# A graph layer's gather with three banks for row sums, three heads in one bank of key-value sums, and edge data kept in step order

## The chip, the cores and the metric

One core of a Trainium2 chip. The metric is the time of one execution on the device, in microseconds; lower is better.

## The reference

```python
# x [6250, 256]; src, dst: 200000 edges, sorted by dst
xn = layernorm(x)
def gat_layer(x, W, a_l, a_r, b, src, dst, n):
    z = (x @ W).reshape(n, heads, d)
    e = leaky(einsum(z, a_l)[src] + einsum(z, a_r)[dst])
    ex = exp(e - segment_max(e, dst)[dst])
    alpha = ex / segment_sum(ex, dst)[dst]
    return segment_sum(z[src] * alpha[:, :, None], dst) + b
gnn = gat_layer(relu(gat_layer(xn, W1, ..., heads=2)), W2, ..., heads=1)
# mix, 8 heads of 32: q, k, v from xn; qn, kn normalised; v1 = [1, v] / N
kv_mod = einsum('ni,nj,ne->ije', kn, kn, v1)      # the key-value sums
y = 0.5 * einsum('ni,nj,ije->ne', qn, qn, kv_mod) + c1 * qn @ (kn.T @ v1) + c2 * sum(v1)
x = x + gnn + proj(y[1:] / y[0])
x = x + sum over 8 experts of softmax_weight * three_layer_mlp(layernorm(x))
```

## The kernel before

The edges, padded, lie in 1,664 tiles of 128. A step is one tile of edges that adds to one block of 128 nodes; a tile that reaches over a block's edge is used in two steps, which makes 1,612 steps for 1,563 tiles. A first stage normalises x, projects z = xn W1, and finds for each step its tile and its block. For each of the two layers, a stage then picks the logits of all edges by one-hot matmuls (units of 16 tiles, 64 matmuls each), a stage of scans on VectorE makes the softmax weights, and a gather stage runs the steps: GpSimd gathers 128 rows of z, ScalarE scales them, TensorE multiplies with a one-hot matrix into a PSUM bank, VectorE adds the bank to the block's accumulator. The first gather also makes keys, values and key-value sums of one block per round of 32 steps, the second also applies them to the queries. The sums of the rows use two banks in turn, the key-value sums four banks, two heads in each. Between softmax and gather the weights are stored in tile order and gathered again in step order. The experts come last.

Of the kernel before, what the change touches and what calls it, by code (L numbers as in the profile page):

```python
# [5 lines left out]
ALU = mybir.AluOpType  # L6
ACT = mybir.ActivationFunctionType
F32 = mybir.dt.float32
# [28 lines left out]
UNITS = (ET + UA - 1) // UA  # L37
# [123 lines left out]
def first_stage(nc, sb, pb, sem, gated, ident, iota, acc, st, elr, ztab, qtab, xtab, mix, keep, D, T, bias, x, src, dst, W1, al1, ar1, b1, b2,  # L161
# [3 lines left out]
    with ctx:  # L165
# [13 lines left out]
        si, sf, zero, hi = T["src_of"], T["dst_of"], T["same"], T["starts"]  # L179
        both = T["ex"][:, :, :].rearrange("p e h -> p (e h)")  # L180
# [3 lines left out]
        ends = t("e_ends", [1, 2])  # L184
        tile_i, ends_i, ends_f = t("e_ti", [P, JT], I32), t("e_lasti", [P, 5, JT], I32), t("e_lastf", [P, 4, JT])
        below = [t(f"e_below{n}", [P, JT, P], BF16) for n in range(2)]
        inside = [t(f"e_inside{n}", [P, JT, (NT, JT)[n]], BF16) for n in range(2)]
        past = [t(f"e_past{n}", [P, JT, (NT, JT)[n]], BF16) for n in range(2)]
        ones_b = t("e_ones", [P, P], BF16)
        step_i, step_f = t("e_si", [P, JT], I32), t("e_sf", [P, JT])  # L190
        before, less = t("e_before", [P, NT]), t("e_less", [P, NT])
        equal, pos = t("e_equal", [P, NT]), t("e_pos", [P, NT])
        bf = t("e_b", [P, JT])
        brow_i = t("e_bri", [JT, P], I32)
        NE, NG = 4, 10
        GE = [t(f"e_g{n}", [P, 2, P]) for n in range(NE)]
# [3 lines left out]
        pt, pp = pb("e_pt", [P, P], ctx), pb("e_pp", [P, 2, P], ctx)  # L200
# [5 lines left out]
        (s_pad, s_ld, s_dw, s_dz, s_b, s_dve, s_io, s_k, s_kz, s_cmp, s_cnt, s_tiles, s_bt, s_br, s_l, s_m, s_r, s_u) = [  # L206
            sem("e_" + n) for n in (
                "pad", "loaded", "edges_stored", "rest_stored", "windowed", "dve", "iota", "edges_ready", "rest_ready", "compared", "counted",
                "tiles_known", "block_T", "brow", "local", "rowT", "rowT_copied", "rows_used")]
        s_ge = [sem(f"e_rows{n}") for n in range(NE)]  # L210
# [11 lines left out]
        with nc.Block() as block:  # L222
            @block.gpsimd
            def _(pool):
# [5 lines left out]
                pool.iota(step_i[:, :], pattern=[[P, JT]], base=0, channel_multiplier=1).then_inc(s_io, 1)  # L230
# [28 lines left out]
                pool.wait_ge(s_dw, 5 * 16)  # L259
# [6 lines left out]
                for j in range(JT):  # L266
                    if j >= NE:
                        pool.wait_ge(s_m, j - NE + 1)
                    off = bass.IndirectOffsetOnAxis(ap=T["tile_of"][:, j:j + 1], axis=0)
                    for a, name in enumerate(("src", "dst")):  # L270
                        pool.indirect_dma_start(GE[j % NE][:, a, :], None, D[name].rearrange("(t e) -> t e", e=P),
                                                off).then_inc(s_ge[j % NE], 16)

            @block.sync
            def _(sp):
# [25 lines left out]
                sp.wait_ge(s_dw, 5 * 16)  # L301
                w = D["window"]
                sp.dma_start(dx[:, :], bass.AP(w.tensor, 0, [[COLS, P], [1, COLS + 2]])).then_inc(s_b, 16)
                sp.wait_ge(s_kz, 1)
                sp.dma_start(D["src_lo"].rearrange("(p c) -> p c", c=COLS), wb[:, 0, :]).then_inc(s_dz, 16)
                for n in range(2):
                    sp.dma_start(D["far"][n].rearrange("(p c) -> p c", c=COLS), wb[:, n + 1, :]).then_inc(s_dz, 16)
                sp.dma_start(D["er1"].rearrange("(p c) h -> p (c h)", c=COLS), zero[:, :]).then_inc(s_dz, 16)
                for h in range(2):
                    half = D["er2"][h * P * COLS // 2:(h + 1) * P * COLS // 2, :]  # L310
                    sp.dma_start(half.rearrange("(p c) h -> p (c h)", c=COLS // 2), zero[:, :]).then_inc(s_dz, 16)
# [9 lines left out]
                sp.wait_ge(s_br, 1)  # L321
                sp.dma_start(D["block_of"].rearrange("(p c) -> p c", c=P), brow_i[:, :]).then_inc(s_b, 16)
                sp.wait_ge(s_b, 32)
                sp.dma_start(T["block_of"][:, :], D["block_of"].rearrange("(a c) -> a c", a=1)).then_inc(s_b, 16)
                sp.wait_ge(s_b, 48)
                sp.wait_ge(s_dz, 6 * 16)
# [5 lines left out]
            def _(dve):  # L332
# [18 lines left out]

                dve.wait_ge(s_io, 5)
                dve.wait_ge(s_id, 4)
                dve.wait_ge(s_ld, 64)
                ch.link(dve.tensor_copy(ends_i[:, 4, :], di[:, P - 1:COLS:P]))
                ch.inc(dve.tensor_scalar(ends_i[:, 0, :], ends_i[:, 4, :], P - 1, None, ALU.bitwise_and))
                ch.link(dve.tensor_scalar(ends_i[:, 1, :], ends_i[:, 4, :], 7, None, ALU.arith_shift_right))
                ch.link(dve.tensor_tensor(ends_i[:, 4, :], ends_i[:, 1, :], tile_i[:, :], ALU.add))
                ch.inc(dve.tensor_scalar(ends_i[:, 2, :], ends_i[:, 4, :], P - 1, None, ALU.bitwise_and))
                ch.link(dve.tensor_scalar(ends_i[:, 3, :], ends_i[:, 4, :], 7, None, ALU.arith_shift_right))  # L360
                ch.link(dve.tensor_copy(ends_f[:, :, :], ends_i[:, 0:4, :]))
                ch.inc(dve.memset(ones_b[:, :], 1.0))
                for n, width in ((0, NT), (1, JT)):
                    ch.inc(dve.tensor_tensor(below[n][:, :, :], spread(iota[:, :], JT, P), bcast(ends_f[:, 2 * n, :], P), ALU.is_gt))
                    ch.inc(dve.tensor_tensor(inside[n][:, :, :], spread(iota[:, :], JT, width), bcast(ends_f[:, 2 * n + 1, :], width), ALU.is_equal))
                    ch.inc(dve.tensor_tensor(past[n][:, :, :], spread(iota[:, :], JT, width), bcast(ends_f[:, 2 * n + 1, :], width), ALU.is_gt))
# [4 lines left out]
                ch.inc(dve.tensor_copy(step_f[:, :], step_i[:, :]))  # L371
                ch.inc(dve.memset(ends[:, 0:1], -1.0))
                ch.inc(dve.memset(ends[:, 1:2], 2.0e6))
                ch.inc(dve.tensor_copy(T["first_dst"][:, :], di[:, 0:1]))
# [11 lines left out]
                ch.link(dve.tensor_scalar(bf[:, :], bf[:, :], 0.0, float(NT - 1), ALU.max, ALU.min))  # L386
                dve.sem_inc(s_tiles, 1)
# [12 lines left out]
                ch.link(dve.tensor_scalar(wi[:, :], si[:, :], P - 1, None, ALU.bitwise_and))  # L400
                shifts(1, 0, K)
                ch.inc(dve.tensor_copy(wb[:, 0, :], wi[:, :]))
                ch.inc(dve.memset(zero[:, :], 0.0))
                ch.link(dve.tensor_scalar(si[:, :], si[:, :], 7, None, ALU.arith_shift_right))
                ch.link(dve.tensor_copy(hi[:, :], si[:, :]))
                ch.link(dve.tensor_scalar(hi[:, :], hi[:, :], float(MID), None, ALU.subtract))
                ch.inc(dve.tensor_copy(wb[:, 1, :], hi[:, :]))
                ch.link(dve.scalar_tensor_tensor(out=wb[:, 2, :], in0=hi[:, :], scalar=1.0, in1=hi[:, :], op0=ALU.add, op1=ALU.mult))
                dve.sem_inc(s_kz, 1)
# [4 lines left out]
                norms(K, NT)  # L414
                shifts(2, K, NT)

# [7 lines left out]
                for g in range(NT // NG):  # L424
                    cut = slice(g * NG, g * NG + NG)
                    dve.wait_ge(s_gr[g % 2], 16 * NG * (g // 2 + 1))
                    for op, to in ((ALU.is_lt, less), (ALU.is_equal, equal)):
# [5 lines left out]
                                                 op0=ALU.mult, op1=ALU.add))  # L433
                ch.link(dve.tensor_tensor(pos[:, :], pos[:, :], equal[:, :], ALU.add))
                ch.link(dve.tensor_copy(T["first_edge"][:, :], pos[:, :]))

                dve.wait_ge(s_b, 16)
                ch.inc(dve.tensor_tensor(T["same"][:, :], dx[:, 0:COLS], dx[:, 1:1 + COLS], ALU.is_equal))
                for a, b, c in ((T["starts"], 0, 1), (T["ends"], 2, 1)):
                    ch.link(dve.tensor_tensor(a[:, :], dx[:, b:b + COLS], dx[:, c:c + COLS], ALU.not_equal))  # L440
                    ch.link(dve.tensor_scalar(a[:, :], a[:, :], -BIG, None, ALU.mult))
                for a, n in ((T["starts"], 0), (T["ends"], 1)):
                    ch.link(dve.tensor_reduce(T["chain"][:, n:n + 1], a[:, :], AX_X, ALU.add))
                dve.wait_ge(s_bt, 1)
                ch.link(dve.tensor_copy(brow_i[:, :], pt[0:JT, :]))
                dve.sem_inc(s_br, 1)
# [10 lines left out]
            def _(pe):  # L457
# [27 lines left out]
                with pe.Fori(0, PAIRS - 1) as i:  # L485
                    for u in range(2):
                        turn(i * 2 + (u + 1), 1 - u)
                        project(i * 2 + u, u)
# [1423 lines left out]
```

## Time and profile before

| | |
|---|---|
| time, median of three | 6482.27 us (6482.05 to 6482.45) |
| the profiled execution | 6481.61 us, span 6479.6 us, mean granted TensorE clock 0.922 |
| busy shares of the span | TensorE 80%, VectorE 57%, ScalarE 41%, GpSimd 51% |
| 0 to 215 us, about | first stage |
| 225 to 525 us, about | logits of layer one; 1,099 matmuls in each 50 us, TensorE busy 49.93 |
| 700 to 1000 us | first gather: TensorE busy 238.93 of 300, VectorE 196.28, ScalarE 139.47, GpSimd 212.96, granted clock 0.92 |
| second gather, GpSimd over the whole | 1,616 gathers, busy 1531.6 us, idle ahead of them 485.9 us, 428.2 of it between issues |
| 5200 to 6479 us | the experts, TensorE busy 1186.44 |

Busy counts an engine's executing instructions alone. "Idle before" is the time an engine stood still ahead of a group of instructions, and after the arrow stands what ended it; "issue" is time in which it waited for nothing that the profile shows. Two passes per f32 matmul are two records.

### The profile page before, as it was taken

How to read it: one execution, taken by the hardware profiler on the slowest of the kernel's cores; microseconds unless marked ns; L12 is line 12 of the kernel's file. 1: busy time of each engine (PE TensorE's matmuls, PEld its weight loads, DVE VectorE, ACT ScalarE, POOL GpSimd, SP SyncE). 2: the span in 40 equal slices, each digit the busy share in tenths (PEclk: the TensorE clock that was granted, in tenths of full speed). 3: DMA queues.
4: the chain of work that ended last, by engine and by line, in shares of the span. 5: the costliest groups of instructions: out<-in, count | busy, mean ns of one | idle time of the engine just before them, and what ended most of it. 6: DMA issues, size and time to landing. Idle time of an engine off the chain costs nothing. (4 is left out here: it accounts for less than half of the span.)

```text
span 6479.6 us, 139542 instructions
## 1 busy us (share of the span) xinstructions
PE 5192.4 (80%) x32853; PEld 3578.8 (55%) x32853; DVE 3683.6 (57%) x7448; ACT 2666.7 (41%) x6829; POOL 3327.4 (51%) x3578
## 2 busy tenths in 40 slices
PE   4693778877887787766678888888888859999999
PEld 3692333333333333336556566656666628888888
DVE  5686666666666666657766656556566562222222
ACT  4000444444444444431045555555555523333333
POOL 4401677777777777733077777777777740000000
PEclk8795899999999999988889999999999969999999
DMA  6551333333333333326533333333333340000000
GB/s 214 127 183 58 99 105 101 102 104 104 101 103 104 103 101 104 104 71 183 174 110 114 114 114 114 114 114 114 114 114 115 114 143 5 5 6 6 5 6 6
DMA packets 292582, 631.35 MB, mean 97 GB/s; under 512 B 80902, under 2 KB 159505, under 8 KB 292410
## 3 DMA queue, kind: packets, MB, share of 16 engines
q0 software_dynamic: 162080, 431.46, 23.6%
q1 hardware_dynamic: 116410, 195.02, 9.1%
q10 hardware_dynamic: 14048, 4.37, 0.6%
q8 instruction: 18, 0.29, 0.0%
q14 instruction: 26, 0.21, 0.0%
HBM read 582.31 MB, written 48.27 MB: 97 GB/s over the span
## 5 line engine op out<-in xcount | busy, mean ns | idle before, releaser
L879 POOL DMA_INDIRECT g_row<-ztab,g_idx x1616 | 1540.8, 953 | 512.5 <-issue 484.9
L879 POOL DMA_INDIRECT w_row<-ztab,w_idx x1616 | 1531.6, 948 | 485.9 <-issue 428.2
L1013 PE MATMUL g_ps<-g_scaled,g_onehot 128*128 128x258 f32 x3232 | 1116.8, 449 | 455.3 <-DVE acc L1106 304.6
L1338 PE MATMUL w_ps<-w_scaled,w_onehot 128*128 128x257 f32 x3232 | 1123.0, 440 | 350.4 <-ACT w_scaled L1270 234.3
L1013 PEld LDWEIGHTS g_ps<-g_scaled,g_onehot 128*128 128x128 f32 x3232 | 564.4, 205 | 1188.6 <-ACT g_scaled L967 594.9
L1270 ACT ACTIVATE w_scaled<-w_row,ex 128x256 f32<-128x256 f32 x1616 | 813.2, 508 | 871.5 <-DMA w_row<-ztab,w_idx 863.9
L1414 DVE TENSOR_TENSOR acc<-acc,w_ps 128x257 f32 x1616 | 682.2, 422 | 764.8 <-PE w_ps L1338 689.7
L1106 DVE TENSOR_TENSOR acc<-acc,g_ps 128x258 f32 x1616 | 683.9, 423 | 717.7 <-PE g_ps L1013 516.3
L967 ACT ACTIVATE g_scaled<-g_row,ex 128x128 f32<-128x128 f32 x3232 | 986.4, 389 | 190.7 <-DMA g_row<-ztab,g_idx 108.7
L1338 PEld LDWEIGHTS w_ps<-w_scaled,w_onehot 128*128 128x128 f32 x3232 | 527.6, 202 | 679.6 <-ACT w_scaled L1270 543.6
L1710 DVE SCALAR_TENSOR_TENSOR acc<-f_pY,f_wt,acc 128x256 f32 (+1 forms) x400 | 175.4, 480 | 842.8 <-PE f_pY L1845 842.8
L1773 ACT ACTIVATE f_h<-f_pH,f_add,f_mul 128x256 f32<-128x256 f32 x800 | 407.8, 560 | 561.2 <-PE f_pH L1824 561.2
L1023 PE MATMUL g_pK<-g_KF,g_vpad 128*97 128x512 f32 (+1 forms) x800 | 483.0, 691 | 2.9 <-DVE g_KF L158 2.9
L1325 PEld LDWEIGHTS w_qY<-KVS,w_QT 128*128 128x128 f32 x3136 | 394.8, 191 | 29.4 <-ACT w_QT L1290 18.0
L1325 PE MATMUL w_qY<-KVS,w_QT 128*128 128x33 f32 x3136 | 386.5, 268 | 0.0
L1824 PE MATMUL f_pH<-f_h,f_w 128*128 128x256 f32 x1600 | 381.8, 381 | 0.6
L1824 PE MATMUL f_pH<-f_xT,f_w 128*128 128x256 f32 x1600 | 379.9, 380 | 0.9 <-ACT f_xT L1779 0.9
L1845 PE MATMUL f_pY<-f_wo,f_h 128*128 128x256 f32 x1600 | 380.5, 381 | 0.0
L1824 PEld LDWEIGHTS f_pH<-f_xT,f_w 128*128 128x128 f32 x1600 | 304.9, 191 | 42.9 <-issue 1.3
L1845 PEld LDWEIGHTS f_pY<-f_wo,f_h 128*128 128x128 f32 x1600 | 300.0, 190 | 47.1 <-issue 8.3
L1824 PEld LDWEIGHTS f_pH<-f_h,f_w 128*128 128x128 f32 x1600 | 300.1, 190 | 45.7 <-issue 6.9
L1311 PE MATMUL w_qT<-ident,w_QF 128*128 128x128 f32 x1764 | 283.8, 286 | 12.2 <-DVE w_QF L158 11.6
(418 smaller groups left out, 6380.2 us busy)
## 6 DMA issues: line engine op xcount, KB each, us to landing
l_loa<-src_lo_d SPq DMA_DIRECT2D x98, 512.0 KB
l_lob<-src_lo_d SPq DMA_DIRECT2D x98, 512.0 KB
g_row<-ztab,g_idx POOLq DMA_INDIRECT x1616
w_row<-ztab,w_idx POOLq DMA_INDIRECT x1616
xtab<-acc SPq DMA_DIRECT2D x1, 6400.0 KB, 28.1
ztab<-zs SPq DMA_DIRECT2D x50, 128.0 KB, 1.7
g_x<-xtab SPq DMA_DIRECT2D x50, 128.0 KB
ztab<-z_zs SPq DMA_DIRECT2D x50, 128.0 KB
```

Of the source, the lines that this page charges most:

```text
L879: pool.indirect_dma_start(G[n][:, :], None, ztab, bass.IndirectOffsetOnAxis(ap=idx[:, slot, first + n:first + n + 1], axis=0)).then_inc(s_ ...
L967: ins = act.activation(GS[:, m, h * w:h * w + w], G[m][:, h * w:h * w + w], ACT.Copy, scale=T["ex"][:, bass.ds(at + n, 1), h])
L1013: pe.matmul(ps[n % NB][:, :], OH[:, m, :], GS[:, m, :], start=True, stop=True).then_inc(s_mm, 1)
L1023: pe.matmul(pK[h % 4][0:rows, :], values, KF[:, h % KEPT * MAIN:(h % KEPT + 1) * MAIN], start=False, stop=False, skip_group_check=True).th ...
L1106: dve.tensor_tensor(to, to, ps[n % NB][:, :], ALU.add).then_inc(s_add, 1)
L1270: act.activation(GS[:, m, 0:C], G[m][:, :], ACT.Copy, scale=T["ex"][:, bass.ds(at + n, 1), 0]).then_inc(s_gs, 1)
L1325: mm = pe.matmul(flat[:, h * V1:(h + nh) * V1], QT[:, g % 3, c % 4, :], rhs, start=False, stop=c == CH - 1, skip_group_check=True)
L1338: pe.matmul(ps[n % NB][:, :], OH[:, m, :], GS[:, m, :], start=True, stop=True).then_inc(s_mm, 1)
L1414: dve.tensor_tensor(to, to, ps[n % NB][:, :], ALU.add).then_inc(s_add, 1)
L1773: ins = act.activation(h[:, e % 2, c, :], p[e % 2][:, c, :], ACT.Relu, bias=add[:, layer, k:k + 1], scale=mul[:, layer, k:k + 1])
L1824: mm = pe.matmul(p[e % 2][:, m, :], w[:, e, c, m * P:m * P + P], h_of(c), start=c == 0, stop=c == 1)
L1845: mm = pe.matmul(pY[e % 2][:, u, :], h2[:, e % 2, c, u * P:u * P + P], wo[:, e, c, :], start=c == 0, stop=c == 1)
```

## The change

Three parts. In the first gather, three PSUM banks take the row sums in turn, and the wait ahead of each matmul looks back three additions, or as far as the bank's last use at a round's start; the key-value sums get three banks instead of four, in which three heads lie in rows 0 to 32, 33 to 65 and 66 to 98, by weights that have zero columns in front of the values. The edges are kept in step order from the first stage on: their source and destination rows are gathered by step before the logits are made, so logits, scans and weights cover 1,612 steps (101 units, not 98), and the weights are transposed in the softmax stage itself; the stage that stored and gathered them is gone. In the first stage the gathers by step come ahead of those by block, their transposes stand between two parts of the projection, the overlapping window is made by two small shifts between partitions, and the stores of zeros come earlier. In the logits stage two rows of ones come by a transfer, not by memsets. The diff, cut to its core:

```diff
-UNITS = (ET + UA - 1) // UA
+UNITS = (STEPS + UA - 1) // UA
...
                 pool.wait_ge(s_tiles, 1)
-                pool.wait_ge(s_dw, 5 * 16)
+                pool.wait_ge(s_dw, 2 * 16)
+                for j in range(JT):
+                    off = bass.IndirectOffsetOnAxis(ap=T["tile_of"][:, j:j + 1], axis=0)
+                    for name, rows_of in (("dst", dst_rows), ("src", src_rows)):
+                        pool.indirect_dma_start(rows_of[:, j * P:j * P + P], None, D[name].rearrange("(t e) -> t e", e=P), off).then_inc(s_ge, 16)
                 for k in range(NT):
                     g = k // NG
                     if k % NG == 0 and g >= 2:
                         pool.wait_ge(s_u, g - 1)
                     pool.indirect_dma_start(GR[g % 2][:, k % NG, :], None, D["dst"].rearrange("(t e) -> t e", e=P),
                                             bass.IndirectOffsetOnAxis(ap=T["row_tile"][:, k:k + 1], axis=0)).then_inc(s_gr[g % 2], 16)
-                for j in range(JT):
-                    if j >= NE:
-                        pool.wait_ge(s_m, j - NE + 1)
-                    off = bass.IndirectOffsetOnAxis(ap=T["tile_of"][:, j:j + 1], axis=0)
-                    for a, name in enumerate(("src", "dst")):
-                        pool.indirect_dma_start(GE[j % NE][:, a, :], None, D[name].rearrange("(t e) -> t e", e=P),
-                                                off).then_inc(s_ge[j % NE], 16)
...
-                sp.dma_start(D["window"][1:1 + P * COLS].rearrange("(p c) -> p c", c=COLS), df[:, :]).then_inc(s_dw, 16)
-                sp.dma_start(D["window"][0:1].rearrange("(a c) -> a c", a=1), ends[:, 0:1]).then_inc(s_dw, 16)
-                sp.dma_start(D["window"][1 + P * COLS:2 + P * COLS].rearrange("(a c) -> a c", a=1), ends[:, 1:2]).then_inc(s_dw, 16)
+                sp.wait_ge(s_zero, 1)
...
+                dve.wait_ge(s_ge, 2 * JT * 16)
+                ch.inc(dve.tensor_tensor(local.rearrange("p (j e) -> p j e", e=P), dst_rows.rearrange("p (j e) -> p j e", e=P),
+                                         bcast(T["first_node"][:, :], P), ALU.subtract))
+                ch.link(dve.tensor_copy(wi[:, :], src_rows[:, :]))
+                dve.sem_inc(s_l, 1)
...
+                for k in range(JS):
+                    a, b = 2 * k, min(2 * k + 2, JT)
+                    dve.wait_ge(s_m, k + 1)
+                    for part, to in enumerate((T["src_of"], T["dst_of"])):
+                        dve.tensor_copy(to[:, :].rearrange("p (r j) -> p j r", j=JT)[:, a:b, :], pp[k % 2][:, 0:b - a, part, :]).then_inc(s_r, 1)
...
-                for j in range(JT):
-                    dve.wait_ge(s_ge[j % NE], 32 * (j // NE + 1))
-                    dve.tensor_scalar(GE[j % NE][:, 1, :], GE[j % NE][:, 1, :], T["first_node"][:, j:j + 1], None,
-                                      ALU.subtract).then_inc(s_l, 1)
-                    dve.wait_ge(s_m, j + 1)
-                    dve.tensor_copy(T["src_of"][:, j * P:j * P + P], pp[:, 0, :]).then_inc(s_r, 1)
-                    dve.tensor_copy(T["dst_of"][:, j * P:j * P + P], pp[:, 1, :]).then_inc(s_r, 1)
-                dve.wait_ge(s_r, 2 * JT)
...
+                pairs(0, K)
+                for k in range(JS):
+                    pe.wait_ge(s_l, 1)
+                    if k >= 2:
+                        pe.wait_ge(s_r, 2 * k - 2)
+                    for j in range(2 * k, min(2 * k + 2, JT)):
+                        for a, rows_of in enumerate((src_rows, local)):
+                            mm = pe.transpose(pp[k % 2][:, j % 2, a, :], rows_of[:, j * P:j * P + P], ident[:, :])
+                    mm.then_inc(s_m, 1)
+                pairs(K, PAIRS - 1)
...
+                    sp.wait_ge(s_rows, 1)
+                    for row in (0, 32):
+                        sp.dma_start(far[row:row + 1, :, :].rearrange("a r e -> a (r e)"), D["ones"].rearrange("(a e) -> a e", a=1)).then_inc(s_ones, 16)
...
-                    for row in (0, 32):
-                        dve.memset(far[row:row + 1, :, :], 1.0).then_inc(s_rows, 1)
...
+                    def weights(h):
+                        pe.wait_ge(s_exp, h + 1)
+                        for n in range(h * per, h * per + per):
+                            _, a, b = groups[n]
+                            if n >= 2:
+                                pe.wait_ge(s_xr, n - 1)
+                            for j in range(a, b):
+                                mm = pe.transpose(px[n % 2][:, j - a, :], vP[0][h][:, j * P:j * P + P], ident[:, :])
+                            mm.then_inc(s_xm, 1)
...
-                        act.activation(vP[0][h][:, :], vP[0][h][:, :], ACT.Exp).then_inc(s_exd, 1)
-                        act.wait_ge(s_exd, h * 17 + 1)
-                        act.dma_start(D["ex"][h].rearrange("(p c) -> p c", c=COLS), vP[0][h][:, :]).then_inc(s_exd, 16)
-                        act.wait_ge(s_exd, h * 17 + 17)
...
-            with nc.Block() as block:
-                @block.gpsimd
-                def _(pool):
-                    for j in range(JT):
-                        if j >= 2:
-                            pool.wait_ge(s_m, j - 1)
-                        off = bass.IndirectOffsetOnAxis(ap=T["tile_of"][:, j:j + 1], axis=0)
-                        for h in range(H):
-                            pool.indirect_dma_start(G[j % 2][:, h, :], None, D["ex"][h].rearrange("(t e) -> t e", e=P),
-                                                    off).then_inc(s_g[j % 2], 16)
-
-                @block.tensor
-                def _(pe):
-                    for j in range(JT):
-                        pe.wait_ge(s_g[j % 2], 16 * H * (j // 2 + 1))
-                        if j:
-                            pe.wait_ge(s_r, j)
-                        for h in range(H):
-                            mm = pe.transpose(pp[:, h, :], G[j % 2][:, h, :], ident[:, :])
-                        mm.then_inc(s_m, 1)
-
-                @block.vector
-                def _(dve):
-                    for j in range(JT):
-                        dve.wait_ge(s_m, j + 1)
-                        dve.tensor_copy(T["ex"][:, j * P:j * P + P, 0:H].rearrange("p e h -> p h e"),
-                                        pp[:, :, :]).then_inc(s_r, 1)
+                        act.activation(vP[0][h][:, :], vP[0][h][:, :], ACT.Exp).then_inc(s_exp, 1)
+                        for n in range(h * per, h * per + per):
+                            _, a, b = groups[n]
+                            act.wait_ge(s_xm, n + 1)
+                            act.copy(T["ex"][:, :, h].rearrange("p (r j) -> p j r", j=JT)[:, a:b, :], px[n % 2][:, 0:b - a, :]).then_inc(s_xr, 1)
+                    act.wait_ge(s_xr, len(groups))
...
-        H, L, NB, KEPT = 2, "a", 2, 4
+        H, L, NB, KEPT, BANKS, SIDES = 2, "a", 3, 4, 3, 2
...
-        vpad, vacc, xacc = t("vpad", [P, HM, 64 + V1]), t("vacc", [P, HM * V1]), t("xacc", [64 + V1, C])
-        v1 = vpad[:, :, 64:64 + V1]
+        vpad, vacc, xacc = t("vpad", [P, HM, BANKS * V1]), t("vacc", [P, HM * V1]), t("xacc", [SIDES * V1, C])
+        v1 = vpad[:, :, (BANKS - 1) * V1:]
...
-        pK = [pb(f"g_pK{n}", [P, 512], ctx) for n in range(4)]
+        pK = [pb(f"g_pK{n}", [P, 512], ctx) for n in range(BANKS)]
...
-                def sum_rows(at, turn, n):
+                def sum_rows(at, turn, n, back):
                     m = n % RING
                     if n % HALF == 0:
 
                         gated(pe, "pe", s_oh, turn * 4 + (2 * (n // HALF) + 2))
 
-                    gated(pe, "pe", s_add, at + (n + 1))
+                    gated(pe, "pe", s_add, at + (NB + n + 1 - back))
                     pe.wait_ge(s_gs, at + (RING + n + 1))
                     pe.matmul(ps[n % NB][:, :], OH[:, m, :], GS[:, m, :], start=True, stop=True).then_inc(s_mm, 1)
 
-                def weights(h):
-
-                    return (V1, v1[:, h, :]) if h < 4 else (ROWS, vpad[:, h, :])
+                def weights(h, slot):
+
+                    return V1 * (slot + 1), vpad[:, h, (BANKS - 1 - slot) * V1:]
 
                 def key_sums(i, h):
 
-                    rows, values = weights(h)
+                    rows, values = weights(h, h // BANKS)
                     gated(pe, "pe", s_kf, i * 9 + (h + 2 if h else 1))
-                    pe.matmul(pK[h % 4][0:rows, :], values, KF[:, h % KEPT * MAIN:(h % KEPT + 1) * MAIN], start=False, stop=False,
+                    pe.matmul(pK[h % BANKS][0:rows, :], values, KF[:, h % KEPT * MAIN:(h % KEPT + 1) * MAIN], start=False, stop=False,
...
-                        sum_rows(i * ROUND, i * 2, n)
+                        sum_rows(i * ROUND, i * 2, n, (2, 2, 5)[n] if n < NB else NB)
```

## Rows read from the trace of the kernel before

**Rows 1.** Groups of instructions, 1000 to 2300 us: busy, mean, idle before, releasers.
```profile
L879 POOL DMA_INDIRECT g_row<-ztab,g_idx x963 | 918.2, 954 | 300.0 <-issue 283.9 <-ACT g_scaled L967 16.1
L1013 PE MATMUL g_ps<-g_scaled,g_onehot 128*128 128x258 f32 x1924 | 662.8, 447 | 264.3 <-DVE acc L1106 183.0 <-ACT g_scaled L967 69.9 <-issue 7.5
L1106 DVE TENSOR_TENSOR acc<-acc,g_ps 128x258 f32 x961 | 406.7, 423 | 425.9 <-PE g_ps L1013 303.5 <-DVE acc L1106 51.0 <-DVE g_nrm L1149 20.9
...
L870 POOL COPY g_idx<-src_of 128x32 int32 x30 | 6.2, 207 | 77.3 <-ACT g_scaled L967 77.3
```

**Rows 2.** Timeline, layer one's exchange: start, duration, engine, instruction.
```profile
597.13 1.59 ACT L805 ACTIVATE l_P01a<-l_P01a 128x1664 f32<-128x1664 f32 x1 [28.71 <-DVEq L799]
...
625.33 0.42 DVE L842 COPY ex<-x_pa 128x256 f32<-128x256 f32 x1 [2.13 <-PE x_pa L835]
```

**Rows 3.** Groups of instructions, 2850 to 3330 us, layer two.
```profile
L670 DVE MEMSET l_farb<- 1x8192 bf16 x2 | 13.8, 6885 | 3.5 <-issue 3.5
...
L842 DVE COPY ex<-x_pb 128x128 f32<-128x128 f32 x13 | 3.8, 292 | 25.4 <-PE x_pb L835 25.4
```

More of the change, by code:

```diff
@@ L193, in first_stage @@
         bf = t("e_b", [P, JT])
[L194 to L196 removed]
+        brow_i = t("e_bri", [P, JT], I32)
+        NG = 10
+        src_rows, dst_rows, local = df, dx[:, 1:1 + COLS], keyB
         GR = [both[:, COLS:COLS + NG * P].rearrange("p (k e) -> p k e", e=P), t("r_g1", [P, NG, P])]
         J = T["ends"][:, 0:NG * P].rearrange("p (k e) -> p k e", e=P)
[L200 removed]
+        pp = [pb(f"e_pp{n}", [P, 2, 2, P], ctx) for n in range(2)]
         pW = pb("p_w", [P, 2, P], ctx)
@@ L300, in _ @@
                 sp.dma_start(bias[:, :], b1.rearrange("h d -> (h d)").partition_broadcast(P)).then_inc(s_bias, 16)
[L301 to L311, printed above, removed]
+                sp.wait_ge(s_tiles, 1)
+                sp.dma_start(D["block_of"].rearrange("(p c) -> p c", c=JT), brow_i[:, :]).then_inc(s_wb, 16)
+                sp.wait_ge(s_wb, 16)
+                sp.dma_start(T["block_of"][:, :], D["block_of"].rearrange("(a c) -> a c", a=1)).then_inc(s_wb, 16)
                 for n in range(parts):
@@ L359, in _ @@
[L359 to L366, printed above, removed]
+                ch.link(dve.tensor_copy(ends_i[:, 2, :], di[:, P - 1:COLS:P]))
@@ L414, in _ @@
                 norms(K, NT)
-                shifts(2, K, NT)
+                dve.wait_ge(s_ge, 2 * JT * 16)
[3 more added lines that the diff above has]
+                dve.sem_inc(s_l, 1)
+                ch.inc(dve.tensor_scalar(di[:, :], wi[:, :], P - 1, None, ALU.bitwise_and))
+                ch.link(dve.tensor_scalar(wi[:, :], wi[:, :], 7, None, ALU.arith_shift_right))
+                ch.inc(dve.tensor_copy(wb[:, 0, :], di[:, :]))
+                ch.link(dve.tensor_copy(hi[:, :], wi[:, :]))
+                shifts(2, K, NT)
+                ch.link(dve.tensor_scalar(hi[:, :], hi[:, :], float(MID), None, ALU.subtract))
+                ch.inc(dve.tensor_copy(wb[:, 1, :], hi[:, :]))
+                ch.link(dve.scalar_tensor_tensor(out=wb[:, 2, :], in0=hi[:, :], scalar=1.0, in1=hi[:, :], op0=ALU.add, op1=ALU.mult))
+                dve.sem_inc(s_kz, 1)
+                ch.inc(dve.tensor_scalar(T["first_dst"][:, :], dst_rows[:, 0:1], float(N - 1), None, ALU.min))
+                for k in range(JS):
[3 more added lines that the diff above has]
+                        dve.tensor_copy(to[:, :].rearrange("p (r j) -> p j r", j=JT)[:, a:b, :], pp[k % 2][:, 0:b - a, part, :]).then_inc(s_r, 1)
+                dve.wait_ge(s_b, 32)
+                dve.wait_ge(s_ez, 48)
+                ch.inc(dve.tensor_tensor(T["same"][:, :], dx[:, 0:COLS], dx[:, 1:1 + COLS], ALU.is_equal))
+                ch.link(dve.tensor_tensor(T["starts"][:, :], dx[:, 0:COLS], dx[:, 1:1 + COLS], ALU.not_equal))
+                ch.link(dve.tensor_scalar(T["starts"][:, :], T["starts"][:, :], -BIG, None, ALU.mult))
+                ch.link(dve.tensor_reduce(T["chain"][:, 0:1], T["starts"][:, :], AX_X, ALU.add))
                 dve.wait_ge(s_bias, 5 * 16)
@@ L433, in _ @@
                                                  op0=ALU.mult, op1=ALU.add))
+                ch.link(dve.tensor_tensor(pos[:, :], pos[:, :], block0[:, :], ALU.add))
                 ch.link(dve.tensor_tensor(pos[:, :], pos[:, :], equal[:, :], ALU.add))
                 ch.link(dve.tensor_copy(T["first_edge"][:, :], pos[:, :]))
[L437 to L446, printed above, removed]
-                for j in range(JT):
-                    dve.wait_ge(s_ge[j % NE], 32 * (j // NE + 1))
-                    dve.tensor_scalar(GE[j % NE][:, 1, :], GE[j % NE][:, 1, :], T["first_node"][:, j:j + 1], None,
-                                      ALU.subtract).then_inc(s_l, 1)
-                    dve.wait_ge(s_m, j + 1)
-                    dve.tensor_copy(T["src_of"][:, j * P:j * P + P], pp[:, 0, :]).then_inc(s_r, 1)
-                    dve.tensor_copy(T["dst_of"][:, j * P:j * P + P], pp[:, 1, :]).then_inc(s_r, 1)
-                dve.wait_ge(s_r, 2 * JT)
+                ch.link(dve.tensor_tensor(T["ends"][:, :], dx[:, 2:2 + COLS], dx[:, 1:1 + COLS], ALU.not_equal))
+                ch.link(dve.tensor_scalar(T["ends"][:, :], T["ends"][:, :], -BIG, None, ALU.mult))
+                ch.link(dve.tensor_reduce(T["chain"][:, 1:2], T["ends"][:, :], AX_X, ALU.add))
+                dve.wait_ge(s_r, 2 * JS)
             @block.tensor
@@ L482, in project, with pairs @@
                     mm.then_inc(s_z, 1)
-                turn(0, 0)
[L485 to L488, printed above, removed]
+                def pairs(first, last_):
+                    with pe.Fori(first, last_) as i:
+                        for u in range(2):
+                            turn(i * 2 + (u + 1), 1 - u)
+                            project(i * 2 + u, u)
+                turn(0, 0)
+                pairs(0, K)
[8 more added lines that the diff above has]
+                pairs(K, PAIRS - 1)
                 turn(NT - 1, 1)
@@ L516, in roots, with neighbours, index_rows @@
                     act.wait_ge(s_norm, n)
+                def neighbours():
+                    act.wait_ge(s_ge, 2 * JT * 16)
+                    act.dma_start(dx[1:P, 0:1], dx[0:P - 1, COLS:COLS + 1]).then_inc(s_b, 16)
+                    act.dma_start(dx[0:P - 1, COLS + 1:COLS + 2], dx[1:P, 1:2]).then_inc(s_b, 16)
+                def index_rows():
+                    act.wait_ge(s_kz, 1)
+                    act.dma_start(D["src_lo"].rearrange("(p c) -> p c", c=COLS), wb[:, 0, :]).then_inc(s_dz, 16)
+                    for n in range(2):
+                        act.dma_start(D["far"][n].rearrange("(p c) -> p c", c=COLS), wb[:, n + 1, :]).then_inc(s_dz, 16)
                 roots(1, 0, K)
@@ L551, in _ @@
                 roots(2, K, NT)
-                pairs(K // 2 - 1, PAIRS - 1)
+                neighbours()
+                pairs(K // 2 - 1, K)
+                index_rows()
+                pairs(K, PAIRS - 1)
                 transposed(NT - 1, 1)
@@ L588, in edge_softmax @@
                 "l_dve", "l_pick", "l_mm", "l_read", "l_er", "l_init", "l_table", "l_er_loaded", "l_far_rows", "l_push_ready")
+            s_ones, = S("l_ones")
             s_lo, s_far = [S(*[f"{name}{n}" for n in range(SLOTS)]) for name in ("l_lo", "l_far")]
-            rounds, left = divmod(UNITS, SLOTS)
+            rounds = (UNITS - 2) // SLOTS
+            left = UNITS - rounds * SLOTS
             with nc.Block() as block:
@@ L661, in _ @@
                     for r in range(left):
-                        unit(0, rounds * SLOTS + r, r, rounds * 32)
+                        unit(0, rounds * SLOTS + r, r % SLOTS, (rounds + r // SLOTS) * 32)
                 @block.vector
@@ L720, in _ @@
                                           banks[n % 2][:, :, 0:H * K].rearrange("p t (h k) -> p t h k", h=H), AX_X, ALU.max).then_inc(s_rd, 1)
+                        if n + 2 < UNITS:
+                            one_hot(n, (r + 2) % SLOTS, (rounds + (r + 2) // SLOTS) * 16)
                     dve.wait_ge(s_rd, 2 + UNITS)
@@ L730, in edge_softmax @@
             carry = t2("m_carry", [P, 2])
-            pt = [pb(f"m_pt{n}{L}", [P, P], c2) for n in range(2)]
+            pt = [pb(f"m_pt{n}{L}", [P, 4, P], c2) for n in range(2)]
+            px = [pb(f"m_px{n}{L}", [P, 4, P], c2) for n in range(2)]
+            groups = [(h, j, min(j + 4, JT)) for h in range(H) for j in range(0, JT, 4)]
+            per = len(groups) // H
             pr = pb(f"m_pr{L}", [1, 2, P], c2)
             pc = pb(f"m_pc{L}", [P, 2], c2)
-            s_dve, s_mm, s_rd, s_row, s_mr, s_ex, s_exd = S("m_dve", "m_T", "m_T_read", "m_row", "m_mr", "m_e", "m_stored")
+            s_dve, s_mm, s_rd, s_row, s_mr, s_ex, s_exp, s_xm, s_xr = S("m_dve", "m_T", "m_T_read", "m_row", "m_mr", "m_e", "m_exp", "m_ex_T", "m_ex_read")
             with nc.Block() as block:
@@ L737, in _ @@
                 def _(pe):
-                    for n in range(H * JT):
+                    for n, (h, a, b) in enumerate(groups):
                         if n >= 2:
                             pe.wait_ge(s_rd, n - 1)
-                        pe.transpose(pt[n % 2][:, :], val[:, n % JT:COLS:JT, n // JT], ident[:, :]).then_inc(s_mm, 1)
+                        for j in range(a, b):
+                            mm = pe.transpose(pt[n % 2][:, j - a, :], val[:, j:COLS:JT, h], ident[:, :])
+                        mm.then_inc(s_mm, 1)
+                    def weights(h):
[4 more added lines that the diff above has]
+                                pe.wait_ge(s_xr, n - 1)
+                            for j in range(a, b):
+                                mm = pe.transpose(px[n % 2][:, j - a, :], vP[0][h][:, j * P:j * P + P], ident[:, :])
+                            mm.then_inc(s_xm, 1)
                     for h in range(H):
@@ L749, in _ @@
                             pe.transpose(pc[:, 0:1], rows_[:, 3, d:d + P], ident[0:1, 0:1]).then_inc(s_mr, 1)
+                            if d == 0 and h:
+                                weights(h - 1)
+                    weights(H - 1)
                 @block.vector
@@ L757, in _ @@
                                                        init[:, er_col + h:er_col + h + 1], ALU.mult, ALU.add))
-                    for n in range(H * JT):
-                        j = n % JT
+                    for n, (h, a, b) in enumerate(groups):
                         dve.wait_ge(s_mm, n + 1)
-                        dve.tensor_copy(vP[0][n // JT][:, j * P:j * P + P], pt[n % 2][:, :]).then_inc(s_rd, 1)
-                    dve.wait_ge(s_rd, H * JT)
+                        dve.tensor_copy(vP[0][h][:, a * P:b * P], pt[n % 2][:, 0:b - a, :].rearrange("p j e -> p (j e)")).then_inc(s_rd, 1)
+                    dve.wait_ge(s_rd, len(groups))
                     def turn(ap, d, n):
@@ L1029, in side_sums @@
                         for h in (n + 4, n):
-                            rows, values = weights(h)
+                            rows, values = weights(h, h // 4)
                             mm = pe.matmul(side[0:rows, :, n, :], values, rest[:, :, h, :], start=h >= 4, stop=h < 4, skip_group_check=True)
@@ L1066, in _ @@
                     tile_sums(TOK, n)
-                for n in range(4):
+                for n in range(BANKS):
                     pe.wait_ge(s_kc, n + 1)
@@ L1174, in _ @@
                 dve.wait_ge(s_kv, HM * (TOK + 1) + KEPT)
-                for n in range(4):
+                for n in range(BANKS):
                     dve.tensor_copy(kvT[:, n, :], pK[n][0:ROWS, :]).then_inc(s_kc, 1)
                 dve.sem_inc(s_vs, 1)
-                for n in range(4):
+                for n in range(BANKS):
                     dve.wait_ge(s_kt, n + 1)
-                    for h, at in ((n, 0), (n + 4, 64)):
+                    for h in range(n, HM, BANKS):
+                        at = h // BANKS * V1
                         sums = pK[n][:, :].rearrange("p (c f) -> p c f", c=4)[:, :, at:at + V1]
```

124 lines of the change are left out of this document (60 added, 64 removed).

## The prediction

> The first gather decides. Its steps come every 1.35 us (1,300 us for 963 gathers). GpSimd is busy 918.2 us and loses 283.9 us between issues, so it could go at 1.25 us a step; for 93 us it waits until ScalarE has scaled rows, 77.3 us of that ahead of its index copies [rows 1]. Behind it TensorE waits 183.0 us for VectorE to empty one of two banks [rows 1]: VectorE's bursts (feature products, matches) delay additions, and each delay reaches TensorE. A third bank takes up most of it. Key sums keep their number and their 512 columns, so packing them costs nothing. GpSimd's 93 us in 1,300 are the ceiling: 150 us over 49 rounds. I take three quarters, 115 us, as three crossings of a round still have two banks' slack and key and side sums still come in bursts.
>
> The exchange after each softmax goes. In layer one it begins at 598.7 us; eight of thirteen groups are done at 625.8, so the last is at 638 [rows 2]. Four groups of transposes and copies take some 5 us instead: 34 us less. In layer two 25.4 us of waiting and 4 us of copies become 3: 26 us less [rows 3]. The one-partition memsets, 13.8 us in each layer, leave VectorE: 25 us less [rows 3]. Three more units of logits per layer cost 15 us. In the first stage a chain of thirteen gathers, transposes and copies leaves the end; I give it 12 us, since GpSimd still issues 76 gathers and TensorE now stands still amid the projection until the edge rows have landed.
>
> Sum: 115 + 34 + 26 + 25 + 12 - 15 = 197 us, 6285 us.
>
> The strongest way to slower: TensorE's own bursts hold the first gather, which gains nothing, and the projection held in the first stage costs 105 us, more than the 85 us of exchange and memsets; with the units that is about 6517 us.
>
> I expect 6285 us, 6235 to 6345; faster 0.96, same 0.02, slower 0.02.

## The result, and the profile after

The changed kernel takes 6261.56 us (median of four, 6256.53 to 6268.01) against 6482.16 us: ratio 0.966, 95% interval 0.9647 to 0.9673, 221 us less. The profiled execution's span is 6260.0 us (before 6479.6 us) at a mean granted clock of 0.936.

Where the 219.6 us between the two profiled spans lie, from the start times of the instructions that bound each stage in the two timelines:

| stretch | before, us | after, us | difference |
|---|---|---|---|
| start to the first logits stage's first memset | 199.1 | 184.8 | -14.3 |
| from there to the first match of layer one | 27.1 | 19.5 | -7.6 |
| logits of layer one (98, now 101 units), to the first scan | 292.0 | 301.8 | +9.8 |
| scans, weights, exchange, to the first row gathered | 122.0 | 83.3 | -38.7 |
| first gather, first to last row gathered | 2195.4 | 2048.6 | -146.8 |
| from there to layer two's first memset | 124.9 | 124.4 | -0.5 |
| from there to the first match of layer two | 26.1 | 18.9 | -7.2 |
| logits of layer two, to the scan | 189.9 | 201.8 | +11.9 |
| scan, weights, exchange, to the first row gathered | 70.7 | 45.6 | -25.1 |
| second gather, first to last row gathered | 2026.6 | 2028.1 | +1.5 |
| the rest, with the experts | 1205.7 | 1203.2 | -2.5 |

Two thirds of the gain are the first gather. The same groups as in [rows 1], same 1,300 us, of the kernel after (busy, mean ns | idle before, releasers):

```profile
L891 POOL DMA_INDIRECT g_row<-ztab,g_idx x1030 | 982.7, 954 | 309.3 <-issue 272.0 <-ACT g_scaled L979 32.0 <-POOL g_idx L882 5.2
L979 ACT ACTIVATE g_scaled<-g_row,ex 128x128 f32<-128x128 f32 x2060 | 704.4, 393 | 480.2 <-DMA g_row<-ztab,g_idx 470.2 <-PE g_ps L1025 4.6 <-issue 3.3
L1025 PE MATMUL g_ps<-g_scaled,g_onehot 128*128 128x258 f32 x2053 | 652.8, 428 | 142.7 <-ACT g_scaled L979 92.2 <-DVE acc L1118 43.9 <-issue 4.2
L1118 DVE TENSOR_TENSOR acc<-acc,g_ps 128x258 f32 x1026 | 433.6, 423 | 363.7 <-PE g_ps L1025 241.4 <-DVE acc L1118 41.6 <-issue 32.8
...
L882 POOL COPY g_idx<-src_of 128x32 int32 x32 | 8.5, 266 | 0.1
```

1,030 rows against 963: 1.262 us a step, not 1.350. GpSimd's 77.3 us of waiting ahead of its index copies is 0.1 us now, and ScalarE waits 470.2 us for rows to land: GpSimd sets the pace. TensorE's wait for additions fell from 183.0 to 43.9 us.

The exchange [rows 2] after, in the timeline: last exponential, last copy of weights, first row of the gather.

```profile
580.62 1.59 ACT L850 ACTIVATE l_P01a<-l_P01a 128x1664 f32<-128x1664 f32 x1 [19.40 <-DVEq L844]
...
586.64 0.46 ACT L854 COPY ex<-m_px1a 128x128 f32<-128x128 f32 x1
...
589.43 0.97 POOL L891 DMA_INDIRECT g_row<-ztab,g_idx  x1 [1.08 <-issue]
```

From the start of the last exponential to the first row it takes 8.8 us; before, 43.2 us (597.1 to 640.3), so 34.4 us went. The other 4.3 us of that stretch are the 26 copies of single transposed logit tiles ahead of the scans, now eight copies of up to four tiles.

The memsets of [rows 3] are gone, but part of their time came back as a wait. Layer one before, the memsets on VectorE, and the DMA view of 199 to 235 us in 40 slices (busy tenths of the 16 engines, then GB/s):

```profile
204.35 6.88 DVE L670 MEMSET l_fara<- 1x8192 bf16 x1 [1.76 <-issue]
212.99 6.88 DVE L670 MEMSET l_fara<- 1x8192 bf16 x1 [1.76 <-issue]
...
DMA  6999999999992000000000000499999999897100
GB/s 22 26 9 11 8 4 6 5 4 6 8 9 6 1 1 0 1 1 1 0 1 1 0 1 6 64 287 219 361 396 374 383 340 283 205 341 289 34 9 1
```

Layer one after, timeline of VectorE, with the ScalarE queue's store of the logit terms:

```profile
183.90 0.40 ACTq L636 DMA_DIRECT2D terms<-elr  x1
184.82 3.47 DVE L695 MEMSET l_fara<- 128x4096 uint32 x1 [2.17 <-PEq L83]
...
194.99 0.10 DVE L721 MEMSET l_pusha<- 1x50 bf16 x1
204.33 0.75 DVE L727 TENSOR_SCALAR l_picka<-l_loa,l_owna 128x2048 bf16<-128x2048 bf16 x1 [9.24 <-DMA l_loa<-src_lo_d]
```

And the DMA view of that stretch, 184 to 215 us, in 40 slices, with its packets:

```profile
DMA  0779899999999999999979789999899999400001
GB/s 0 24 27 12 10 9 6 5 3 3 5 3 5 11 21 48 32 108 100 63 58 111 106 180 307 388 367 400 284 331 213 223 350 355 160 23 7 0 1 37
...
q10 hardware_dynamic: 6436, 0.14, 59.7%
q1 hardware_dynamic: 875, 3.21, 45.9%
```

6,400 of the packets are the term store's, 16 bytes each. From the first of them to the last, 184.9 to 197.5 us, the DMA engines are some nine tenths busy and move 3 to 48 GB/s. In the kernel before, these packets went out in 199.2 to 210.5 us, while VectorE was in its memsets; now the first unit's match, which needs a load of another queue, waits 9.24 us (10.97 us in layer two). The Trainium skill, DMA: Bandwidth & Descriptors, Specifications, says that a transfer has to be at least 512 bytes for line rate; this trace agrees, with 3 to 48 GB/s under 16-byte packets and 307 to 400 GB/s in the best slices of the loads that follow.

### The profile page after: what moved, and what is told of

It is laid out like the page before. It is cut to its first block and busy times, and to the rows that moved or that the text cites. A ratio compares the mean times of both kernels' runs of the same rounds, so it can differ in the third digit from the quotient of the medians.

```text
span 6260.0 us, 140135 instructions
## 1 busy us (share of the span) xinstructions
PE 5067.6 (81%) x33230; PEld 3614.6 (58%) x33230; DVE 3659.9 (58%) x7385; ACT 2773.9 (44%) x6841; POOL 3297.1 (53%) x3539
## 5 line engine op out<-in xcount | busy, mean ns | idle before, releaser
L979 ACT ACTIVATE g_scaled<-g_row,ex 128x128 f32<-128x128 f32 x3232 | 1081.0, 393 | 643.1 <-DMA g_row<-ztab,g_idx 607.5
L1025 PE MATMUL g_ps<-g_scaled,g_onehot 128*128 128x258 f32 x3232 | 1017.6, 427 | 224.5 <-ACT g_scaled L979 103.0
L1025 PEld LDWEIGHTS g_ps<-g_scaled,g_onehot 128*128 128x128 f32 x3232 | 591.5, 203 | 798.0 <-ACT g_scaled L979 466.7
L1035 PE MATMUL g_pK<-g_KF,g_vpad 128*33 128x512 f32 (+2 forms) x800 | 458.6, 658 | 206.5 <-DVE g_KF L158 204.2
```

Of the source, the lines that this page charges most:

```text
L979: ins = act.activation(GS[:, m, h * w:h * w + w], G[m][:, h * w:h * w + w], ACT.Copy, scale=T["ex"][:, bass.ds(at + n, 1), h])
L1025: pe.matmul(ps[n % NB][:, :], OH[:, m, :], GS[:, m, :], start=True, stop=True).then_inc(s_mm, 1)
L1035: pe.matmul(pK[h % BANKS][0:rows, :], values, KF[:, h % KEPT * MAIN:(h % KEPT + 1) * MAIN], start=False, stop=False, skip_group_check=True ...
```

## The experiments

All were timed beside the kernel before. The first four ran on one chip and share its runs, 6479.38 us; the last two share 6478.74 us; beside the changed kernel it took 6482.16 us. So a difference between an experiment and the changed kernel's 6261.56 us is good to some 3 us, and the stretches below say more. "Stretch" is from the first to the last row gathered in the first gather.

### e1_two_banks: the third bank taken back

```diff
-        H, L, NB, KEPT, BANKS, SIDES = 2, "a", 3, 4, 3, 2
+        H, L, NB, KEPT, BANKS, SIDES = 2, "a", 2, 4, 3, 2
...
-                        sum_rows(i * ROUND, i * 2, n, (2, 2, 5)[n] if n < NB else NB)
+                        sum_rows(i * ROUND, i * 2, n, NB)
```

> The changed kernel with its row sums in two banks again, each matmul waiting for the addition before last; packing of the key-value sums, step order and all else stay. If the third bank is what sped up the first gather, the stretch from its first to its last gather goes back from 2,049 us to about 2,195 us, TensorE's wait for VectorE's additions in 1,300 us of it rises from 44 us to about 180 us, and the kernel takes about 6,408 us. The rival, that the packed key-value sums or the step order sped it up, keeps the stretch near 2,050 us and the kernel near 6,262 us.

Measured: 6401.74 us (ratio to before 0.9884, 0.9868 to 0.9901), stretch 2177.7 us. Groups, 1000 to 2300 us:

```profile
L891 POOL DMA_INDIRECT g_row<-ztab,g_idx x968 | 923.1, 954 | 301.8 <-issue 283.8 <-ACT g_scaled L979 18.0
L1025 PE MATMUL g_ps<-g_scaled,g_onehot 128*128 128x258 f32 x1940 | 661.3, 444 | 276.3 <-DVE acc L1118 202.8 <-ACT g_scaled L979 68.5 <-issue 1.8
...
L875 DVE TENSOR_TENSOR g_onehot<-g_numbers,dst_of 128x1024 f32<-128x1024 f32 x121 | 147.3, 1218 | 18.7 <-DVE g_numbers L1174 18.7
```

The steps come as in the kernel before but for 1% (968 against 963 in 1,300 us); TensorE waits somewhat more for additions (202.8 against 183.0 us) and GpSimd somewhat less. The third bank is worth 129 of the 147 us of stretch. The other 18 us came with the rest of the change (packing, step order), which no run splits with two banks. So packing and step order together cost the gather nothing; neither was run alone with two banks.

Not all of the 140 us between the two kernels is the bank's. Fifty statistics instructions of VectorE ahead of the experts, whose code is the same in both, lie further apart (median ns of one, first and last start; the changed kernel, then this one):

```profile
L137 DVE BATCH_NORM_STATS2 f_stats<-acc x50: 426/427/429, 5099.2 to 5121.8; - x50
...
L137 DVE BATCH_NORM_STATS2 f_stats<-acc x50: 426/427/428, 5223.9 to 5259.0; - x50
```

That is 22.6 us against 35.1 us, and 34.7 to 35.2 us in the other three kernels with two banks below. Its cause stays open; it is no part of the gather.

### e2_gather_alone: the new first gather in the kernel before

```diff
 # the kernel before, with this function of the kernel after:
+def gather_and_sum(nc, sb, pb, sem, gated, ident, iota, ztab, qtab, xtab, mix, keep, acc, T):
+        H, L, NB, KEPT, BANKS, SIDES = 2, "a", 3, 4, 3, 2
...
```

> The kernel before with the new first gather alone (three banks for row sums, three heads in a bank of key-value sums); edges stay in tile order, with the exchange after each softmax. If the gather's gain stands by itself, its stretch is about 2,050 us and the kernel takes 6,482 - 147 = 6,335 us. If it needs the rest of the change, the kernel stays over 6,400 us.

Measured: 6327.83 us (0.977, 0.9754 to 0.9787), 151.6 us less than before; stretch 2049.3 us, as in the changed kernel's 2048.6 us. The gain needs nothing of the step order.

### e3_few_products: two banks, VectorE's feature products cut

```diff
 # two banks as above, and in the products of the first gather (their second operand and their target are cut alike):
...
-    same = bass.AP(kn.tensor, kn.offset, [part, [DM, heads], [0, 16], [1, DM]])
+    same = bass.AP(kn.tensor, kn.offset, [part, [DM, heads], [0, 2], [1, DM]])
```

> The changed kernel with two banks, and the eight feature products of a round cut from 16 rows to 2 (64 of 512 columns), so the key-value sums are left incomplete; that takes some 4.3 us of a 43 us round off VectorE and nothing off TensorE. If VectorE's bursts ahead of its additions are what two banks can't absorb, most of the loss goes: the first gather's stretch falls from about 2,195 to some 2,100 us or less, the kernel to 6,310 us or less. If TensorE's own bursts (key-value sums, side sums, projection) are what matters, the stretch stays within 20 us of 2,195.

Measured: 6405.46 us, stretch 2176.2 us. Groups, 1000 to 2300 us:

```profile
L1034 PE MATMUL g_ps<-g_scaled,g_onehot 128*128 128x258 f32 x1942 | 659.5, 443 | 282.5 <-DVE acc L1127 201.5 <-ACT g_scaled L988 75.6 <-issue 1.9
...
L167 DVE TENSOR_TENSOR g_KF<-g_KF,g_numbers 128x64 f32<-128x64 f32 x243 | 52.0, 214 | 0.0
```

A product takes 214 ns instead of 680, and TensorE waits 201.5 us for additions, as with full products. So the length of the feature products plays no part.

### e4_short_sums: two banks, TensorE's key-value sums cut

```diff
-                    pe.matmul(pK[h % BANKS][0:rows, :], values, KF[:, h % KEPT * MAIN:(h % KEPT + 1) * MAIN], start=False, stop=False,
+                    pe.matmul(pK[h % BANKS][0:rows, 0:64], values, KF[:, h % KEPT * MAIN:h % KEPT * MAIN + 64], start=False, stop=False,
```

> The changed kernel with two banks, and each key-value sum on TensorE cut from 512 to 64 columns (the rest of the sums is left out); VectorE keeps its full work. That takes about 7 us of a 43 us round off TensorE. If TensorE's own bursts are what two banks can't absorb, the first gather's stretch falls from about 2,195 us to near GpSimd's floor of 2,030 us, the kernel to about 6,245 us. If VectorE's bursts alone set the loss, TensorE would still wait for them: the stretch stays above 2,140 us, the kernel above 6,350 us.

Measured: 6464.36 us, stretch 2239.8 us: slower with less work. Groups, and the windows view of the same 1,300 us (busy time with counts of PE, PEld, DVE, ACT and POOL, then granted clock, DMA share, GB/s), of this kernel and then of the one with two banks and full sums:

```profile
L1025 PE MATMUL g_ps<-g_scaled,g_onehot 128*128 128x258 f32 x1879 | 811.7, 543 | 290.5 <-DVE acc L1118 203.2 <-ACT g_scaled L979 67.9 <-issue 11.7
...
L1035 PE MATMUL g_pK<-g_KF,g_vpad 128*99 128x64 f32 (+1 forms) x470 | 83.4, 269 | 0.0
```

```profile
1000.00:2300.00 1300.00, 1009.50 (x3109) 561.91 (x3107) 831.15 (x1913) 603.76 (x1965) 902.62 (x971) 0.75 0.35 101
...
1000.00:2300.00 1300.00, 1023.13 (x3223) 489.28 (x3222) 854.44 (x1964) 616.42 (x2025) 928.63 (x999) 0.93 0.36 104
```

The granted clock fell to 0.75, from 0.93 in the same window with full sums, and a row sum's matmul takes 543 ns instead of 444. The run can't say what TensorE's own bursts cost, since it changed the speed of every matmul; that question stays open.

### Where TensorE waits with two banks

A stretch of the two-bank kernel's timeline (start, duration; in brackets idle time and what ended it):

```profile
1508.35 1.23 DVE L875 TENSOR_TENSOR g_onehot<-g_numbers,dst_of 128x1024 f32<-128x1024 f32 x1 [0.62 <-DVE g_numbers L1174]
1509.49 0.41 DVE L876 TENSOR_SCALAR g_scaled<-ex 128x16 f32 x1
1509.57 0.42 DVE L1118 TENSOR_TENSOR acc<-acc,g_ps 128x258 f32 x1
1509.90 0.35 DVE L1125 TENSOR_SCALAR g_vpad<-g_qkv,mask 128x256 f32<-128x256 f32 x1
1510.16 0.25 DVE L1127 TENSOR_SCALAR g_vpad<-ones,mask 128x8 f32<-128x8 f32 x1
...
1511.36 0.42 DVE L1118 TENSOR_TENSOR acc<-acc,g_ps 128x258 f32 x1 [0.95 <-PE g_ps L1025]
1512.07 1.22 PE L1025 MATMUL g_ps<-g_scaled,g_onehot 128*128 128x258 f32 x2 [1.07 <-DVE acc L1118]
```

The match of 1.23 us stands ahead of step 0's addition, and TensorE stops at step 1 or 2 of the round. Added up from TensorE's instructions, 1200 to 1700 us, by a row sum's place in the round of 32 (us of waiting for additions per round; a dash is less than 0.02):

```
place                       1     2     3     6    10    14    18    22    23    26    29    30    31   all
two banks                0.17  1.67  1.06  0.39  0.67  0.55  0.48  1.05     -  0.29  0.24  0.26     -  6.84
two banks, few products  0.23  1.51  1.06  0.33  0.67  0.55  0.48  1.05     -  0.36  0.25  0.26     -  6.75
two banks, short matches 0.24     -  1.07  0.47  0.38  0.58     -  1.18     -     -  0.54  0.30     -  4.75
three banks              0.21     -  0.62     -     -     -     -     -  0.41     -     -  0.04  0.22  1.56
```

The key-value sums stand behind the row sums of places 3, 7, 11 and so on. With two banks 5.37 of the 6.84 us fall on the third row sum behind one (2, 6, 10 and so on): two banks are filled in a row, and the third row sum needs the addition of two places earlier. By the kernel's order VectorE makes its matches ahead of the additions of places 0, 8, 16 and 24, which the row sums of places 2, 10, 18 and 26 need. Its feature products stand ahead of the additions of places 2, 6, 10 and so on, which the row sums of places 4, 8, 12 need, and those do not wait.

### e5_short_matches: two banks, VectorE's matches cut

```diff
 # two banks as above, and in the matches of the first gather (the other 112 columns are set to zero once):
...
-    numbers = bass.AP(iota.tensor, iota.offset, [list(iota.ap[0]), [0, HALF], [1, P]])
+    numbers = bass.AP(iota.tensor, iota.offset, [list(iota.ap[0]), [0, HALF], [1, 16]])
```

> The changed kernel with two banks, and VectorE's four one-hot matches of a round made over 16 of 128 columns (the rest of the one-hot stays zero, so the first gather's sums are left incomplete). It takes about as much off VectorE as cutting the feature products did, some 4.2 us of a 43 us round, but directly ahead of additions for which TensorE was seen to wait, and leaves TensorE's work as it is. If what two banks can't absorb are VectorE's matches falling behind a key-value sum of TensorE, most waits at the third row sum after them go: TensorE's wait for additions in 1,300 us falls from 203 us to some 130 us, the first gather's stretch from about 2,190 to some 2,100 us, the kernel to about 6,320 us. If only TensorE's own bursts and the length of the bank's round trip matter, nothing changes: 6,402 us, as with the feature products cut.

Measured: 6297.77 us (0.9723, 0.9708 to 0.9738), stretch 2082.3 us. Groups, 1000 to 2300 us:

```profile
L901 POOL DMA_INDIRECT g_row<-ztab,g_idx x1017 | 971.4, 955 | 311.3 <-issue 291.8 <-ACT g_scaled L989 19.5
L1035 PE MATMUL g_ps<-g_scaled,g_onehot 128*128 128x258 f32 x2031 | 673.0, 430 | 270.6 <-DVE acc L1129 149.5 <-ACT g_scaled L989 111.4 <-issue 2.9
...
L885 DVE TENSOR_TENSOR g_onehot<-g_numbers,dst_of 128x128 f32<-128x128 f32 x127 | 36.0, 284 | 19.9 <-DVE g_numbers L1185 19.9
```

The matches lost 3.7 us a round (four times 1,218 - 284 ns), the feature products had lost 3.7 us too (eight times 680 - 214 ns); the first gave 95 us of stretch, the second 1.5 us. In the table above the waits at places 2, 10, 18 and 26, right behind the matches, fall from 3.11 to 0.38 us a round, and those at 6, 14, 22 and 30 stay (2.25 and 2.53 us). What counts is not how busy VectorE is but what stands ahead of an addition that TensorE needs next. With short matches two banks recover 95 of the third bank's 129 us. A part of the 95 us is not the wait itself: the granted clock in these 1,300 us was 0.96 instead of 0.93, and a row sum's matmul took 430 ns instead of 444. The run doesn't separate the two.

### e6_terms_later: the term store behind the first loads

```diff
-                    act.dma_start(D["terms"].rearrange("(k p) c -> p k c", p=P), elr[:, :, :]).then_inc(s_tab, 16)
                     act.wait_ge(s_rows, 1)
-                    with act.Fori(0, rounds) as i:
+                    for r in range(SLOTS):
+                        load_far(0, r, r)
+                    act.dma_start(D["terms"].rearrange("(k p) c -> p k c", p=P), elr[:, :, :]).then_inc(s_tab, 16)
+                    with act.Fori(1, rounds) as i:
```

> The changed kernel, with the store of the logit terms (6,400 pieces of 16 bytes) issued behind the first four units' far rows instead of ahead of them, in both layers. If this store is what the first logits unit waits behind now that the memsets no longer cover it, VectorE's first match starts 6 to 9 us earlier after the stage's start in each layer and the kernel is some 10 to 18 us faster than 6,262 us, as long as the store does not hold up later units by as much. The rival, that the transfer of the rows of ones itself or the 2 MB of first loads take that long, leaves the wait of 9.2 us and 11.0 us and the kernel at 6,262 us.

Measured: 6259.00 us (0.9659, 0.9645 to 0.9672), the same as without it. Timeline of VectorE in layer one:

```profile
183.69 3.47 DVE L697 MEMSET l_fara<- 128x4096 uint32 x1 [2.17 <-PEq L83]
...
194.12 0.75 DVE L729 TENSOR_SCALAR l_picka<-l_loa,l_owna 128x2048 bf16<-128x2048 bf16 x1
...
205.29 1.82 DVE L734 TENSOR_REDUCE l_vala<-l_b1a 128x1600 f32 x1 [2.65 <-DMA dst_f<-e_dstf]
...
216.75 1.83 DVE L734 TENSOR_REDUCE l_vala<-l_b1a 128x1600 f32 x1 [6.58 <-PE l_b1a L681]
```

And of ScalarE's queue: far rows of the first four units, the store, far rows of the next ones.

```profile
187.29 2.52 ACTq L634 DMA_DIRECT2D l_fara<-far  x8
189.84 0.41 ACTq L639 DMA_DIRECT2D terms<-elr  x1
200.22 38.85 ACTq L634 DMA_DIRECT2D l_fara<-far  x22
```

The first match starts 10.4 us after the memset, not 19.5 us, so the store was what it waited behind. Later units then stand still for 2.65 and 6.58 us. In both orders the seventeenth match starts equally late after the memset (68.9 and 68.3 us in layer one, 55.1 and 54.7 us in layer two), and from memset to scan layer one takes 320.2 us against 321.3 us. Store and far rows share one queue here, and the first issue of far rows behind the store took 11.80 us; whether the later units waited for that queue or for busy DMA engines is not split, and the store on another queue was not run.

## Why the prediction was right, and which steps missed

The forecast was 6285 us (6235 to 6345), faster; 6261.6 us was measured. The main cause is the third PSUM bank for the row sums of the first gather. With it taken back alone, the stretch from the first to the last gathered row took 2177.7 us instead of 2048.6 us, 129 us more, and the kernel 6401.7 us, 140 us more. Some 12 of these 140 us lie in fifty VectorE instructions ahead of the experts, which the edit doesn't touch. The new gather put alone into the kernel before took 6327.8 us, 151.6 us less.

- **GpSimd's waits are the ceiling of the first gather: right, and it was nearly reached.** They were 93 us in 1,300, worth 150 us over 49 rounds. From first to last row the gather went from 2195.4 to 2048.6 us, 146.8 us less; 129 us of that is the third bank, and 18 us came with the packing and the step order, not split further. The step that missed is the cut to three quarters, 115 us, made because three row sums at a round's crossing were said to keep the slack of two banks and TensorE's sums still come in bursts. In the kernel it is two row sums, those of places 0 and 1. With three banks TensorE waits 43.9 us instead of 183.0 us for additions in those 1,300 us. GpSimd may run 8 to 16 rows ahead of ScalarE, and ScalarE as far ahead of TensorE, and its wait ahead of its index copies fell from 77.3 to 0.1 us, so what is left of TensorE's waits no longer reaches it. This one term accounts for 32 us, more than the 23 us between forecast and result.
- **VectorE's bursts delay additions, and two banks hand each delay on: half right.** The prediction named feature products and one-hot matches. In the changed kernel with two banks again, cutting the products from 680 to 214 ns changed nothing (2176 against 2178 us from first to last row); cutting the matches from 1,218 to 284 ns, the same 3.7 us of a round of 32 row sums, brought it to 2082 us, in part by a higher granted clock (0.96 against 0.93). Matches stand directly ahead of an addition whose bank TensorE wants next; products stand ahead of additions whose row sums never waited. "Each delay reaches TensorE" was wrong.
- **Packing three heads of the key-value sums into one bank costs nothing: right as far as run.** With packing, step order and two banks the gather took 2178 us against 2195 us, and a key-value matmul 682 against 689 ns. Packing by itself was not run.
- **Dropping the exchange of the softmax weights through memory, 34 and 26 us: right.** In layer one 34.4 us went; 4.3 us more came from copying up to four transposed tiles at once, which the sum had not counted. In layer two the whole stretch from scan to gather, such copies included, lost 25.1 us.
- **Two memsets per layer, 25 us in both layers: over-sized, 14.8 us.** The logits stage's first match starts 7.6 and 7.2 us earlier. The memsets had covered a store of 6,400 pieces of 16 bytes, during which the DMA engines are some nine tenths busy; now the first unit's loads come late by 9.2 and 11.0 us. With the store moved behind the first loads the first match came 9 us earlier, later units lost the same time, and the kernel took 6259.0 us.
- **Three more units of logits per layer, 15 us: under-sized.** The logits stretches grew by 9.8 and 11.9 us, 21.7 us. Layer one's is three units of 2.9 us and a little. Layer two's is twice what three units of 1.9 us explain. Its units still come every 1.88 us, but the first sixteen take 36.2 us instead of 32.6 us, and from the last match to the scan it takes 6.0 us instead of 4.2 us; no run isolates the cause.
- **The first stage, 12 us: right in size, 14.3 us, with one step that did not happen.** TensorE was expected to stand still amid the projection until the edge rows had landed. It did not: its first transpose of edge rows starts without a wait, and all its waits there are 2.0 us, against 25.1 us in the kernel before. So the strongest way to slower, 105 us lost there, did not come. The parts of this stage were not run one by one.

By size the gain exceeded the sum by 32 us in the gather, 4 in the exchange stretches, 2 in the first stage and 1 to 2 in the stages that the change doesn't touch, and fell short of it by 10 at the memsets and 7 at the units. The misses outside the gather take 9 us off together, so the result lies closer to the forecast than its largest term; that is luck.

## What to carry to other kernels

When an engine further down the chain holds the one that sets the pace back, read how much the pace setter waits: it is the ceiling of what another buffer can give, and here 147 of 150 us came. Look for what stands directly ahead of the work that frees a buffer, not for what keeps that engine busiest: equal time cut at two places gave 95 us and 1.5 us. An instruction that is removed may have been covering a transfer; ask what runs beside it before its whole time is counted as gain.

## What was not expected of the hardware

Less matmul work made the matmuls slower. In the changed kernel with two banks and the key-value sums cut from 512 to 64 columns, the mean granted clock over 1,300 us of the gather was 0.75 instead of 0.93 of 2.4 GHz, a mix of stretches at 1.2 and at 2.4 GHz. A row sum's matmul took 543 ns instead of 444, and the kernel 6464.4 instead of 6401.7 us. TensorE had been given shorter matmuls between otherwise equal work; its busy time was 1,010 us of 1,300 against 1,023 us, as each of the others took longer. The Trainium skill, TensorE: Matmul & The Clock Gate, Part 1, says that "the default state is throttled, and activity releases the throttle"; this run agrees, with 0.75 against 0.93.

A store of 100 KB in pieces of 16 bytes kept the DMA engines some nine tenths busy for 12.6 us. Ahead of the first loads or behind them on the same queue, it cost the stage the same 9 us.

Fifty equal VectorE instructions ahead of the experts, 427 ns each, took 22.6 us from first to last start in the changed kernel and 35.1 us in the one with two banks again, though only code of the first gather differs. No run shows why.
